# New instruction orders ahead of and behind the loop, on all five queues of a cross-attention and FP4 feed-forward kernel

## The chip, the cores and the metric

The kernel runs on the 8 cores of one Trainium2 chip. Each core takes 8 of the 64 sequences of 128 tokens and runs the same program; nothing is exchanged between cores. The metric is the device time in microseconds of the slowest core.

## What is computed

```python
def attention(x, ctx, pos, Wq, Wkv, Wout, bout):        # 32 heads of 16, per sequence of 128 tokens
    q = (x @ Wq).reshape(b, n, 32, 16)
    k, v = split(ctx @ Wkv)
    q, k = apply_axial_rope(q, pos), apply_axial_rope(k, pos)   # sines and cosines of pos * freqs
    w = softmax(einsum('bqhd,bkhd->bhqk', q, k) / 4)
    return einsum('bhqk,bkhd->bqhd', w, v).reshape(b, n, 512) @ Wout + bout

def ffn(x, packed weights, scales):                      # FP4 weights, groups of 128
    gate, up = split(x @ dequant(gate_up).T)             # 1408 each
    y = (silu(gate) * up) @ dequant(down).T
    return y / sqrt(mean(y * y) + 1e-6)

x = x + attention(layernorm(x), ctx_1024, pos, ...)
return x + ffn(layernorm(x), ...)
```

## The kernel before, in words

A tile is one sequence of 128 tokens, so a core has tiles 0 to 7. Attention runs tile by tile; the feed-forward part runs in two chunks of 4 tiles. Every queue (TensorE as PE, VectorE as DVE, ScalarE as ACT, GpSimd as POOL, and SP, which issues all DMAs) has its order written out by hand as a list of calls to small helpers, each of which waits on semaphores and issues a few instructions. An engine works through its list strictly in order. The lists have four parts: a prologue (tiles 0 to 2 are prepared, tile 0 is attended), a loop `for t in range(1, 5)`, a transition (tiles 5 to 7, the unpacking of the down weights, the first seven rounds of the feed-forward part), and `rounds(...)`, which writes the rest of the feed-forward part.

What the helpers do, as far as the prediction speaks of them (n is a tile, u one of its 8 units of four heads):

- Loads on SP: `load_x`, `load_ctx`, `load_piece` (packed FP4 weights); `spread_k(n)` (6 DMAs) and `spread_q(n)` (3 DMAs) copy the transposed keys and queries into `kstack` and `qstack`, from which the scores are made.
- Start on DVE: `stats`, `mean_variance`, then `normalise(n)` (L759, writes `kr` from x), `angles()` (L706 to L729, 18 small instructions of 16 or 64 columns). On POOL `rstd(n)` (L252, L254), `set_zeros(kstack)` (L273, a memset of 4096 columns), `set_values()` (L292, two memsets of 1024 columns, L295). On ACT `sine_tables()` (an activation table load and L375 to L378), and `weight_high`, which rounds a part of a weight (L394); its remainder is made on DVE for K and Q (L735, L742), on POOL for V and Wout (`value_weight_low`, L281; `out_weight_low`, L287).
- Per tile on PE: `x_transpose`, `ctx_transpose`, `q_project` (12 matmuls into bank misc_c, may be split in two), `k_project` and `v_project` (6 each into misc_a), `q_transpose`, `k_transpose`; `scores(n, u)` (L1165), `e_transpose`, `values`; `out_transpose`, `attn_transpose`, `out_project`. Between two of them ACT copies the rounded part out of the bank (`x_hi`, `ctx_hi`, `q_hi`, `k_hi`) and DVE the remainder (`x_lo`, `ctx_lo`, `q_lo`, `k_lo`).
- Rope: DVE `rope_q(n)` and `rope_k(n)` (L800, L803, two products each), then POOL `rope_add_q` (L269) and `rope_add_k` (L264). Both use one scratch, `sine_products`, so `rope_k(n)` waits for the add of `rope_q(n)` from tile 1 on. The normalised x of the next tile (`normalise`) and the rope of k share the buffer `kr`, so `x_transpose(n+1)` waits also for the transposition of the q of tile n and its remainder (`q_lo(n)`, L786).
- Softmax: DVE `maxima(n, u)` (L827) writes the shift, ACT `exps(n, u)` (L444) the exponentials. `scores(n, u)` writes the bank that `exps(n, u-2)` has read, and waits for that.
- Unpacking: `unpack(i, steps)` on DVE takes piece i of the FP4 weights apart, nibble by nibble: each step is L66, L68 (tensor_scalar) and L71 (tensor_tensor), 256 columns. `unit_transpose` on PE turns the result, `gu_copy` on ACT or `down_scaled` on DVE writes the weights.

```python
def x_transpose(n):
    pe.wait_ge(sem.xn_done, n + 1)
    wait(pe, sem.qlo_done, n)
...
def scores(n, u):
    ...
    wait(pe, sem.exp_done, U - 1)
...
def rope_k(n):
    dve.wait_ge(sem.k_done, n + 1)
    ...
    if n >= 1:
        dve.wait_ge(sem.qr_done, n + 1)
    rope_products(MA, n, b.kr).then_inc(sem.kmul_done, 1)
```

Of the kernel before, what the change touches and what calls it, by code (L numbers as in the profile page):

```python
# [78 lines left out]
def layer(nc, sem, c, b, tmp, w, ps, f, A_x, A_ctx, A_pos, A_wq, A_wkv, A_wo, A_bout, A_gu, A_gus, A_dn, A_dns, tiles):  # L79
# [61 lines left out]
    with nc.Block() as block:  # L141

        @block.sync
        def _(sp):
# [63 lines left out]
            load_piece(0)  # L208
            load_ctx(1)
            load_x(1)  # L210
            sp.dma_start(tmp.wo[:, :, :], A_wo.rearrange("(k p) n -> p k n", p=P)).then_inc(sem.wo_loaded, 16)
            spread_k(0)
            spread_q(0)
            load_x(4)
            load_x(2)
            load_ctx(3)
            load_piece(1)
            sp.dma_start(b.gu_scale[:, :, :], A_gus).then_inc(sem.gu_scale_loaded, 16)
            sp.dma_start(c.bout[:, :], A_bout.rearrange("(a n) -> a n", a=1).broadcast_to([P, DIM])).then_inc(
                sem.bout_loaded, 16)  # L220
            load_x(3)
            load_ctx(2)
            spread_k(1)
            spread_q(1)
            load_piece(2)
            spread_q(2)
            spread_k(2)
            for t in range(1, 5):
                load_ctx(t + 3)
                if t + 4 < tiles:  # L230
                    load_x(t + 4)
                load_piece(t + 2)
                spread_k(t + 2)
                spread_q(t + 2)
            sp.wait_ge(sem.q_done, tiles)
# [3 lines left out]
            load_piece(7)  # L239
            load_piece(8)  # L240
            spread_q(7)
# [6 lines left out]
        def _(pool):  # L248
# [7 lines left out]
            def add_bias(m):  # L256

                pool.wait_ge(sem.xn_done, m + 1)
# [30 lines left out]
            def set_values():  # L289
# [4 lines left out]
                for v in b.v:  # L294
# [24 lines left out]
            out_weight_low(2)  # L319
            rope_add_q(1)  # L320
            out_weight_low(3)
            rope_add_k(1)
            rstd(2)
            rope_add_q(2)
            pool.wait_ge(sem.bout_loaded, 16)
            add_bias(0)
            rope_add_k(2)
            add_bias(1)
            add_bias(2)
            rstd(3)  # L330
            for t in range(1, 5):
# [3 lines left out]
                rope_add_k(t + 2)  # L335
            add_bias(7)
            norm.rstd(pool, 0)
            rope_add_q(7)
# [3 lines left out]
            f.add_halves(pool, 0, 0, 0)  # L342
            f.add_halves(pool, 0, 0, 1)
            down_low(pool, 2)
            f.add_halves(pool, 0, 1, 0)
            f.h_low(pool, 0, 0)
            down_low(pool, 3)
            f.add_halves(pool, 0, 1, 1)
            f.h_low(pool, 0, 1)
            f.add_halves(pool, 0, 2, 0)  # L350
# [5 lines left out]
            f.h_low(pool, 0, 3)  # L356
            norm.rstd(pool, 1)
            f.add_halves(pool, 0, 4, 1)
            f.add_halves(pool, 0, 5, 0)
            f.h_low(pool, 0, 4)  # L360
# [8 lines left out]
        def _(act):  # L369
# [329 lines left out]
        def _(dve):  # L699
# [1409 lines left out]
```

## Time and profile before

| | us |
|---|---|
| median of 3 runs | 366.59 |
| lowest, highest run | 365.22, 366.78 |
| the profiled execution | 366.54 |
| its span on the slowest core (core 4) | 364.7 |
| spans of all cores | 362.5 to 364.7 |

Busy share of the span on core 4: PE 91%, DVE 75%, ACT 70%, POOL 43%. The span starts at 0; all times in the text are microseconds from there. What lies outside the span in the profiled execution is 366.54 - 364.7 = 1.8 us.
### The profile page before, as it was taken

How to read it: one execution, taken by the hardware profiler on the slowest of the kernel's cores; microseconds unless marked ns; L12 is line 12 of the kernel's file. 1: busy time of each engine (PE TensorE's matmuls, PEld its weight loads, DVE VectorE, ACT ScalarE, POOL GpSimd, SP SyncE). 2: the span in 40 equal slices, each digit the busy share in tenths (PEclk: the TensorE clock that was granted, in tenths of full speed). 3: DMA queues.
4: the chain of work that ended last, by engine and by line, in shares of the span. 5: the costliest groups of instructions: out<-in, count | busy, mean ns of one | idle time of the engine just before them, and what ended most of it. 6: DMA issues, size and time to landing. Idle time of an engine off the chain costs nothing.

```text
span 364.7 us, 6361 instructions; the slowest of 8 cores (362.5 to 364.7 us)
## 1 busy us (share of the span) xinstructions
PE 331.5 (91%) x2172; PEld 261.3 (72%) x2172; DVE 274.9 (75%) x492; ACT 257.0 (70%) x592; POOL 158.3 (43%) x151
## 2 busy tenths in 40 slices
PE   0475897899999999999999998999999999999994
PEld 0344675687877778787787776887888878888873
DVE  3777889599797987988999979866666585655563
ACT  1724496688979898887999887656576676666552
POOL 8059408013040310604002266867556696565643
PEclk9995999699999999999999999999999999999999
DMA  6849688942939659197660000000000020000003
GB/s 173 257 79 121 152 120 99 125 78 52 123 60 126 100 78 125 31 123 182 113 88 1 2 2 0 1 2 0 1 2 0 0 103 15 0 0 3 0 0 115
DMA packets 17455, 24.19 MB, mean 66 GB/s; under 512 B 6416, under 2 KB 7440, under 8 KB 17296
## 3 DMA queue, kind: packets, MB, share of 16 engines
q1 hardware_dynamic: 17424, 23.79, 38.2%
q8 instruction: 17, 0.28, 0.4%
q14 instruction: 14, 0.11, 0.1%
HBM read 9.11 MB, written 2.10 MB: 31 GB/s over the span
## 4 chain that ended last, share of the span: by engine, by line
PE 83%; DVE 9%; POOL 3%; ACT 3%; issue 2%; POOLq 0%; DVEq 0%; ACTq 0%
PE et_ps L1802 8%; PE et_ps L1101 8%; PE scores L1784 7%; PE misc_c L1090 7%; PE scores L1785 7%; PE misc_a L1090 6%; PE misc_b L1090 6%; PE av_ps L1187 6%; PE scores L1165 4%; PE misc_b L1802 4%; PE av_ps L1802 4%; PE misc_a L1784 4%; PE misc_a L1785 4%; PE misc_b L1101 3%; PE misc_c L1101 2%
## 5 line engine op out<-in xcount | busy, mean ns | idle before, releaser
L444 ACT ACTIVATE e<-scores,shift 128x128 f32<-128x128 f32 x256 | 73.5, 394 | 8.3 <-DVE shift L827 6.5
L1594 POOL TENSOR_TENSOR part<-part 128x512 f32<-128x512 f32 x43 | 57.8, 1345 | 29.1 <-DVE part L1713 29.0
L1713 DVE SCALAR_TENSOR_TENSOR part<-scores,gu_scale_columns,part 128x512 f32<-128x512 f32 x58 | 43.3, 748 | 27.7 <-ACT part L1652 27.2
L1652 ACT ACTIVATE part<-scores,gu_scale_columns 128x512 f32<-128x512 f32 x58 | 39.9, 687 | 29.9 <-PE scores L1785 29.9
L1784 PE MATMUL scores<-zT,w_gu 128*128 128x512 f32 x116 | 46.5, 401 | 1.5 <-DVE part L1713 1.5
L269 POOL TENSOR_TENSOR qr<-qr,sine_products 128x512 f32<-128x512 f32 x8 | 10.2, 1279 | 84.7 <-DVE sine_products L803 84.7
L827 DVE TENSOR_REDUCE shift<-scores 128x4 f32<-128x512 f32 x64 | 43.5, 685 | 3.0 <-PE scores L1165 2.9
L1785 PE MATMUL scores<-zT,w_gu 128*128 128x512 f32 x116 | 45.3, 390 | 0.0
L453 ACT ACTIVATE et<-et_ps 128x512 f32<-128x512 f32 x64 | 39.5, 625 | 6.6 <-PE et_ps L1101 5.3
L1101 PE MATMUL et_ps<-ident,e 128*128 128x128 f32 x256 | 40.6, 282 | 0.0
L1601 POOL TENSOR_TENSOR h<-part,h 128x512 fp32r<-128x512 f32 x21 | 27.5, 1309 | 25.8 <-ACT h L1672 25.8
L1802 PE MATMUL et_ps<-w_dn,h 128*128 128x512 f32 x132 | 36.7, 390 | 0.0
L1101 PEld LDWEIGHTS et_ps<-ident,e 128*128 128x128 f32 x256 | 29.3, 143 | 5.6 <-issue 3.8
L1165 PE MATMUL scores<-kstack,qstack 96*128 96x256 f32 x128 | 29.8, 316 | 3.8 <-ACT e L444 3.3
L1713 DVE SCALAR_TENSOR_TENSOR part<-misc_a,gu_scale_columns,part 128x512 f32<-128x512 f32 x28 | 21.0, 749 | 14.7 <-ACT part L1652 13.3
L1090 PE MATMUL misc_a<-wkv,cT 128*128 128x512 f32 x96 | 28.7, 438 | 3.7 <-DVE wkv L735 3.4
L1652 ACT ACTIVATE part<-misc_a,gu_scale_columns 128x512 f32<-128x512 f32 x30 | 20.6, 688 | 16.0 <-PE misc_a L1785 16.0
L1090 PE MATMUL misc_c<-wq,xT 128*128 128x512 f32 x96 | 28.7, 438 | 1.4 <-DVE wq L742 1.4
L1802 PEld LDWEIGHTS et_ps<-w_dn,h 128*128 128x128 f32 x132 | 24.8, 188 | 5.3
L1784 PEld LDWEIGHTS scores<-zT,w_gu 128*128 128x128 f32 x116 | 21.8, 188 | 7.5 <-DVE part L1713 2.8
L1187 PE MATMUL av_ps<-et,v 128*32 128x128 f32 x512 | 26.7, 288 | 0.2 <-ACT avT L460 0.2
L1165 PEld LDWEIGHTS scores<-kstack,qstack 96*128 96x128 f32 x128 | 20.6, 192 | 7.4 <-ACT e L444 4.8
(141 smaller groups left out, 700.7 us busy)
## 6 DMA issues: line engine op xcount, KB each, us to landing
kstack<-kT SPq DMA_DIRECT2D x48, 128.0 KB, 4.6
qstack<-qT SPq DMA_DIRECT2D x24, 256.0 KB, 7.1
x_all<-in_x SPq DMA_DIRECT2D x8, 256.0 KB, 6.4
out<-x_all SPq DMA_DIRECT2D x8, 256.0 KB, 2.0
dn_scale<-in_L_ffn_down_scales SPq DMA_DIRECT2D x1, 1408.0 KB, 7.2
ctx<-in_ctx SPq DMA_DIRECT2D x8, 128.0 KB, 7.7
wkv_raw<-in_L_xattn_Wkv SPq DMA_DIRECT2D x2, 512.0 KB, 8.4
wq_raw<-in_L_xattn_Wq SPq DMA_DIRECT2D x1, 1024.0 KB, 9.7
```

The lines of the kernel that those rows point to most:

```text
L444: last = act.activation(b.e[u % 2][:, i * P:(i + 1) * P], S[u % 2][:, i * P:(i + 1) * P], ACT.Exp, bias=b.shift[u % 2][:, i:i + 1])
L827: dve.tensor_reduce(b.shift[u % 2][:, :], S[u % 2][:, :].rearrange("p (h k) -> p h k", k=P), AX.X, ALU.max, negate=True).then_inc(sem.shif ...
L1090: last = nc.tensor.matmul(out, x, m, start=(i == 0), stop=(i == len(pairs) - 1))
L1101: last = nc.tensor.transpose(bank[:, k * P:(k + 1) * P], src[:, k * P:(k + 1) * P], c.ident[:, :])
L1165: last = nc.tensor.matmul(S[u % 2][:, 2 * P * i:2 * P * (i + 1)], b.qstack[n % 2][:, 2 * u + i, :], b.kstack[n % 2][:, :, 2 * u + i, :], s ...
L1187: last = nc.tensor.matmul(AV[32 * i:32 * i + 32, (u % 4) * P:(u % 4 + 1) * P], b.v[t % 2][:, 4 * u + i, :], b.et[u % 2][:, i * P:(i + 1) * P],
L1594: engine.tensor_tensor(x[:, :], x[:, :], b.part[kind][1][i % RING][:, :], ALU.add).then_inc(sem.up_added if kind else sem.gate_added, 1)
L1652: act.activation(part[:, :], bank[:, :], ACT.Copy, scale=scale).then_inc(sem.act_scaled, 1)
L1713: dve.scalar_tensor_tensor(out=part[:, :], in0=bank[:, :], scalar=scale, in1=part[:, :], op0=ALU.mult, op1=ALU.add).then_inc(sem.dve_scale ...
L1784: self.nc.tensor.matmul(bank[:, :], w.gu[:, g, column:column + P], zT[1][:, g, :], start=True, stop=False)
L1785: self.nc.tensor.matmul(bank[:, :], w.gu[:, g, column:column + P], zT[0][:, g, :], start=False, stop=True).then_inc(sem.product_done, 1)
L1802: last = self.nc.tensor.matmul(self.ps.y[j][:, :], b.h[a][k % RING][:, j * P:(j + 1) * P], w.dn[x][:, k, :], start=(k == 0 and (a, x) == ( ...
```

## The change

The body of the loop is as it was, and so is every helper, but for one thing: the wait for `bout_loaded` has gone from POOL's list into `add_bias(0)`. All else is order. In the prologue and in the transition the calls stand in another order on all five queues. No instruction is added or taken away by the source, apart from a table load of ACT that the compiler places: with `sine_tables()` at the head of ACT's list one load ahead of it serves the first part, where there were two (one ahead of the first copy, one ahead of the sines).

```diff
 SP
             load_x(0)
+            load_ctx(0)
             sp.dma_start(tmp.pos[:, :, :], A_pos).then_inc(sem.pos_loaded, 16)
-            load_ctx(0)
...
             load_piece(0)
+            load_x(1)
             load_ctx(1)
-            load_x(1)
...
             spread_q(0)
-            load_x(4)
             load_x(2)
-            load_ctx(3)
+            load_x(3)
             load_piece(1)
...
             spread_k(1)
             spread_q(1)
+            load_x(4)
             load_piece(2)
 POOL
+            rstd(0)
             set_zeros(b.kstack[0])
-            rstd(0)
             set_values()
             rope_add_k(0)
+            value_weight_low(0)
+            value_weight_low(1)
             rstd(1)
             rope_add_q(0)
-            value_weight_low(0)
-            value_weight_low(1)
+            set_zeros(b.kstack[1])
             out_weight_low(0)
-            set_zeros(b.kstack[1])
+            rope_add_q(1)
             out_weight_low(1)
+            rope_add_k(1)
...
 ACT
+            sine_tables()
             ctx_hi(0)
+            x_hi(0)
             weight_high(K_PARTS[0])
-            x_hi(0)
             weight_high(K_PARTS[1])
-            sine_tables()
             weight_high(Q_PARTS[0], SOFTMAX_SCALE)
...
 DVE
             stats(0)
             mean_variance(0)
+            angles()
             normalise(0)
-            angles()
...
             rope_k(0)
+            unpack(0, (0,))
             stats(1)
             mean_variance(1)
-            unpack(0, (0,))
+            k_lo(0)
             rope_q(0)
-            k_lo(0)
+            unpack(0, (1,))
             normalise(1)
-            unpack(0, (1,))
             q_lo(0)
+            ctx_lo(1)
             x_lo(1)
-            unpack(0, (2, 3))
-            ctx_lo(1)
+            unpack(0, (2,))
             rope_q(1)
+            unpack(0, (3,))
+            rope_k(1)
             maxima(0, 0)
-            rope_k(1)
             maxima(0, 1)
...
             maxima(0, 7)
+            unpack(1, (2,))
             rope_k(2)
-            unpack(1, (2, 3))
             maxima(1, 0)
+            q_lo(2)
             maxima(1, 1)
-            q_lo(2)
+            unpack(1, (3,))
...
+            residual(6)
             down_scaled(2, MC)
+            down_scaled(3, MA)
             unpack(8, (0,))
-            maxima(7, 6)
-            maxima(7, 7)
-            down_scaled(3, MA)
-            residual(6)
+            f.dve_scaled(dve, 0, 0, 0, 1)
             unpack(8, (1,))
-            f.dve_scaled(dve, 0, 0, 0, 1)
...
 PE
             q_project(0, 1)
+            v_project(0)
             q_transpose(0)
+            ctx_transpose(1)
             x_transpose(1)
-            v_project(0)
-            q_project(1, 0)
-            ctx_transpose(1)
-            q_project(1, 1)
             k_project(1)
+            q_project(1)
+            q_transpose(1)
             pe.wait_ge(sem.kstack_set, 1)
             scores(0, 0)
             scores(0, 1)
-            q_transpose(1)
+            k_transpose(1)
+            e_transpose(0, 0)
...
```

POOL at the start, before (`v0` and `v1` are written by `set_values`):

```order
L273 MEMSET kstack0 96x4096
L252 TENSOR_TENSOR rstd<-mv,ln_eps 128x1
L254 TENSOR_TENSOR rstd<-rstd,minus_half 128x1
L292 MEMSET v0 128x1024
L292 MEMSET v1 128x1024
```

and after:

```order
L254 TENSOR_TENSOR rstd<-mv,ln_eps 128x1
L256 TENSOR_TENSOR rstd<-rstd,minus_half 128x1
L277 MEMSET kstack0 96x4096
L296 MEMSET v0 128x1024
L296 MEMSET v1 128x1024
```

The three memsets stand behind the two rstd instructions now. At the same place DVE has the 18 instructions of the angles ahead of `normalise(0)`, which was its third instruction.

POOL a little later, from `rope_add_k(0)` on, before (`wkv1` is the remainder of the V weights, `wo1` that of Wout):

```order
L264 TENSOR_TENSOR kr<-kr,sine_products 128x512
L252 TENSOR_TENSOR rstd<-mv,ln_eps 128x1
L254 TENSOR_TENSOR rstd<-rstd,minus_half 128x1
L269 TENSOR_TENSOR qr<-qr,sine_products 128x512
L281 TENSOR_TENSOR wkv1<-wkv_raw,wkv0 128x512 x2
L287 TENSOR_TENSOR wo1<-wo_raw,wo0 128x512
L273 MEMSET kstack1 96x4096
```

and after:

```order
L268 TENSOR_TENSOR kr<-kr,sine_products 128x512
L285 TENSOR_TENSOR wkv1<-wkv_raw,wkv0 128x512 x2
L254 TENSOR_TENSOR rstd<-mv,ln_eps 128x1
L256 TENSOR_TENSOR rstd<-rstd,minus_half 128x1
L273 TENSOR_TENSOR qr<-qr,sine_products 128x512
L277 MEMSET kstack1 96x4096
L291 TENSOR_TENSOR wo1<-wo_raw,wo0 128x512
```

The second memset stands right behind `rope_add_q(0)`, where three operations of the weights stood between; beside it DVE has `unpack(0, (1,))` and `normalise(1)`, in this order.

PE from `x_transpose(1)` to `k_transpose(1)`, before:

```order
L1090 MATMUL misc_c<-wq0,xT1 128x512 x2
L1111 MATMUL misc_a<-ident,ctx1 128x128 x2
L1090 MATMUL misc_c<-wq0,xT1 128x512 x2
L1090 MATMUL misc_c<-wq0,xT0 128x512 x4
L1090 MATMUL misc_a<-wkv1,cT0 128x512 x2
L1090 MATMUL misc_a<-wkv0,cT1 128x512 x2
L1090 MATMUL misc_a<-wkv0,cT0 128x512 x2
L1165 MATMUL scores0<-kstack0,qstack0 128x256 x2
L1165 MATMUL scores1<-kstack0,qstack0 128x256 x2
L1101 MATMUL misc_c<-ident,qr 128x128 x4
L1165 MATMUL scores0<-kstack0,qstack0 128x256 x2
L1101 MATMUL et_ps0<-ident,e0 128x128 x4
```

and from its Q projection on, after:

```order
L1098 MATMUL misc_a<-wkv0,cT0 128x512 x2
L1098 MATMUL misc_c<-wq1,xT0 128x512 x4
L1098 MATMUL misc_c<-wq0,xT1 128x512 x4
L1098 MATMUL misc_c<-wq0,xT0 128x512 x4
L1109 MATMUL misc_c<-ident,qr 128x128 x4
L1173 MATMUL scores0<-kstack0,qstack0 128x256 x2
L1173 MATMUL scores1<-kstack0,qstack0 128x256 x2
L1109 MATMUL misc_a<-ident,kr 128x128 x4
L1109 MATMUL et_ps0<-ident,e0 128x128 x4
L1236 MATMUL misc_c<-ident16,value 128x128 x8
```

The K projection of tile 1 stood last of the projections, behind that of Q; now the 12 matmuls of Q come last, and the transposition of q (`ident,qr`) stands right behind them, ahead of the first scores. The transposition of k (`misc_a<-ident,kr`) stands ahead of the first `e_transpose` and of `scores(0, 2)`.

DVE on the way into the loop, before:

```order
L800 TENSOR_TENSOR kr<-misc_a,cos 128x512
L803 TENSOR_TENSOR sine_products<-misc_a,sin 128x512
L66 TENSOR_SCALAR value<-packed1 128x256
L68 TENSOR_SCALAR sign<-packed1 128x256
L71 TENSOR_TENSOR value<-value,sign 128x256
L66 TENSOR_SCALAR value<-packed1 128x256
L68 TENSOR_SCALAR sign<-packed1 128x256
L71 TENSOR_TENSOR value<-value,sign 128x256
L827 TENSOR_REDUCE shift0<-scores0 128x4
```

and after:

```order
L832 TENSOR_REDUCE shift1<-scores1 128x4
L66 TENSOR_SCALAR value<-packed1 128x256
L68 TENSOR_SCALAR sign<-packed1 128x256
L71 TENSOR_TENSOR value<-value,sign 128x256
L805 TENSOR_TENSOR kr<-misc_a,cos 128x512
L808 TENSOR_TENSOR sine_products<-misc_a,sin 128x512
L832 TENSOR_REDUCE shift0<-scores0 128x4
L791 TENSOR_TENSOR qT<-misc_c,qT 128x512
L832 TENSOR_REDUCE shift1<-scores1 128x4
```

Two steps of unpacking stood between `rope_k(2)` and `maxima(1, 0)`, whose exponentials `scores(1, 2)` waits for; now one stands ahead of `rope_k(2)` and the other behind `maxima(1, 1)`.

## Rows read from the trace of the kernel before

**Rows 1.** page, part 2: the granted clock in 40 slices of 9.1 us, in tenths:

```profile
PEclk9995999699999999999999999999999999999999
```

**Rows 2.** windows by stage: start, end, length, busy us and instructions of each engine, clock, DMA:

```profile
0.00:62.55 62.55, 39.68 (x224) 29.33 (x224) 46.97 (x87) 33.77 (x79) 32.55 (x39) 0.92 0.76 142
62.55:70.40 7.85, 5.02 (x35) 3.50 (x36) 5.29 (x11) 5.33 (x16) 1.29 (x2) 0.57 0.97 139
70.40:158.00 87.60, 87.60 (x758) 68.95 (x758) 74.30 (x149) 74.29 (x208) 19.43 (x21) 1.00 0.63 88
158.00:206.40 48.40, 47.84 (x450) 37.85 (x448) 44.84 (x92) 44.19 (x127) 8.54 (x6) 1.00 0.52 88
206.40:226.00 19.60, 18.55 (x126) 13.78 (x123) 15.53 (x30) 16.24 (x26) 11.14 (x7) 1.00 0.00 1
```

**Rows 3.** timeline of DVE at the start: start, length, line, operation, idle before it:

```profile
5.04 0.18 DVE L753 BATCH_NORM_AGGREGATE mv<-bn 128x2 f32<-128x6 f32 x1
6.45 2.04 DVE L759 TENSOR_SCALAR kr<-x_all,mv,rstd 128x512 f32<-128x512 f32 x1 [1.22 <-POOL rstd L254]
8.41 0.39 DVE L706 TENSOR_SCALAR ang<-pos 128x16 f32<-128x16 f32 x4
...
10.60 0.42 DVE L768 TENSOR_TENSOR cT<-misc_a,cT 128x256 fp32r<-128x256 f32 x1
```

**Rows 4.** timeline of POOL: the memsets, and the weights ahead of the second:

```profile
2.12 3.51 POOL L273 MEMSET kstack<- 96x4096 uint32 x1
...
6.36 1.85 POOL L292 MEMSET v<- 128x1024 f32 x2
...
26.18 2.77 POOL L281 TENSOR_TENSOR wkv<-wkv_raw,wkv 128x512 fp32r<-128x512 f32 x2
...
30.16 3.52 POOL L273 MEMSET kstack<- 96x4096 uint32 x1
```

**Rows 5.** line L759, all of its instructions: shortest, median, longest in ns:

```profile
L759 DVE TENSOR_SCALAR kr<-x_all,mv,rstd x8: 538/548/2039, 6.4 to 153.5; 128x512 f32<-128x512 f32 x8
```

**Rows 6.** timeline of ACT: the second table load, and the Q weights:

```profile
12.11 1.28 ACT L375 ACT_TABLE_LOAD   x1
...
14.64 2.17 ACT L394 ACTIVATE wq<-wq_raw 128x512 fp32r<-128x512 f32 x4
```

**Rows 7.** chain that ended last, to 75 us: start, length, what:

```profile
17.84 2.93 PE misc_c L1090 x6
...
26.50 1.41 DVE value L66
...
29.13 1.57 DVE value L71
...
31.37 1.09 PE misc_c L1101 x4
...
40.07 1.28 POOL qr L269
...
44.16 0.67 PE misc_a L1101 x4
...
46.23 1.66 PE misc_a L1090 x6
...
59.97 1.65 DVE value L71
```

**Rows 8.** windows of PE alone: length, busy, granted clock, DMA share, GB/s:

```profile
36.00:37.00 1.00, 1.00 (x5) 0.84 1.06 115
...
64.00:65.00 1.00, 0.00 (x0) 0.50 1.07 125
...
71.00:72.00 1.00, 1.00 (x7) 1.00 1.06 127
```

**Rows 9.** timeline of PE: the two longest waits behind 50 us, ahead of the last rounds:

```profile
65.38 0.80 PE L1165 MATMUL scores<-kstack,qstack 96*128 96x256 f32 x2 [2.83 <-ACT e L444]
...
222.37 0.50 PE L1784 MATMUL scores<-zT,w_gu 128*128 128x512 f32 x1 [1.05 <-DVE part L1713]
```

More of the change, by code:

```diff
@@ L256, in add_bias @@
             def add_bias(m):
+                if m == 0:
+                    pool.wait_ge(sem.bout_loaded, 16)
                 pool.wait_ge(sem.xn_done, m + 1)
@@ L906, in _ @@
             k_lo(1)
+            maxima(0, 2)
             normalise(2)
@@ L971, in _ @@
+            maxima(5, 6)
+            rope_q(7)
+            ctx_lo(7)
+            maxima(5, 7)
             divide(4, 1)
             norm.mean_variance(dve, 0)
-            maxima(5, 5)
-            ctx_lo(7)
-            rope_q(7)
-            maxima(5, 6)
+            rope_k(7)
+            maxima(6, 0)
+            maxima(6, 1)
             attn_lo(4)
-            rope_k(7)
-            maxima(5, 7)
             unpack(6, (1,))
-            maxima(6, 0)
+            dve.wait_ge(sem.qT_done, tiles)
@@ L982, in _ @@
+            norm.normalise(dve, 0, 0)
+            maxima(6, 2)
+            maxima(6, 3)
+            k_lo(7)
+            q_lo(7)
             unpack(6, (2,))
-            maxima(6, 1)
+            residual(4)
+            maxima(6, 4)
+            dve.wait_ge(sem.kT_done, tiles)
+            norm.normalise(dve, 0, 1)
             unpack(6, (3,))
-            maxima(6, 2)
-            k_lo(7)
-            maxima(6, 3)
-            residual(4)
-            q_lo(7)
-            norm.normalise(dve, 0, 0)
@@ L991, in _ @@
-            maxima(6, 4)
-            norm.normalise(dve, 0, 1)
-            divide(5, 0)
-            norm.normalise(dve, 0, 2)
-            maxima(6, 5)
-            divide(5, 1)
-            down_scaled(0, MA)
-            norm.low(dve, 0, 0, 0)
-            maxima(6, 6)
-            attn_lo(5)
-            unpack(7, (0,))
-            maxima(6, 7)
-            norm.low(dve, 0, 0, 1)
+            maxima(6, 5)
+            divide(5, 0)
+            norm.low(dve, 0, 0, 0)
+            divide(5, 1)
@@ L1004, in _ @@
+            maxima(6, 6)
+            down_scaled(0, MA)
+            attn_lo(5)
+            maxima(6, 7)
+            unpack(7, (0,))
+            norm.low(dve, 0, 0, 1)
+            unpack(7, (1,))
+            norm.normalise(dve, 0, 2)
+            maxima(7, 0)
+            maxima(7, 1)
+            residual(5)
             down_scaled(1, MA)
+            maxima(7, 2)
             norm.normalise(dve, 0, 3)
-            maxima(7, 0)
-            norm.low(dve, 0, 0, 2)
-            unpack(7, (1,))
@@ L1009, in _ @@
-            residual(5)
-            maxima(7, 1)
             divide(6, 0)
-            maxima(7, 2)
-            unpack(7, (2,))
             maxima(7, 3)
             divide(6, 1)
-            unpack(7, (3,))
-            norm.low(dve, 0, 0, 3)
+            norm.low(dve, 0, 0, 2)
             maxima(7, 4)
             attn_lo(6)
+            unpack(7, (2,))
             maxima(7, 5)
+            unpack(7, (3,))
+            maxima(7, 6)
+            norm.low(dve, 0, 0, 3)
+            maxima(7, 7)
@@ L1032, in _ @@
             f.dve_scaled(dve, 0, 0, 1, 1)
-            unpack(8, (3,))
             f.dve_scaled(dve, 0, 0, 1, 3)
@@ L1434, in _ @@
             f.pe_part(pe, 0, 0, 1)
+            e_transpose(7, 7)
             pe.wait_ge(sem.fw_done, 4)
-            for n in range(2, 4):
-                f.pe_part(pe, 0, 0, n)
-            values(7, 4)
-            out_transpose(7, 0)
-            f.pe_part(pe, 0, 0, 4)
-            values(7, 5)
-            e_transpose(7, 7)
-            for n in range(5, 7):
+            for n in range(2, 5):
                 f.pe_part(pe, 0, 0, n)
```

378 lines of the change are left out of this document (189 added, 189 removed).

## The prediction

> **What bounds the kernel now.** I read the clock line of the page first: TensorE runs at its upper level but for slices 3 and 7 (27 to 36 us, 64 to 73 us) and small losses beside them [rows 1]. Then the stages: from 70.4 to 158 us PE is busy all the time, in the transition (158 to 206.4) but for 0.56 us, and in the first seven feed-forward rounds (206.4 to 226) but for 1.05 us [rows 2]. An order can win nothing in the loop and at most 1.6 us in the transition. The room lies ahead of 70.4 us, where PE is busy for 39.7 of 62.55 us and then for 5.0 of 7.85. There the chain of waits [rows 7] runs through DVE and POOL, not PE, and names two knots. One is 26.5 to 31.4: one step of unpacking stands between tile 1's x and `q_lo(0)`, its three instructions take 1.4, 1.2 and 1.6 us beside POOL, and `x_transpose(1)` starts at 31.37. The other is 59.97 to 65.38: the last two steps of piece 1 hold up `maxima(1, 0)`, and `scores(1, 2)` waits 2.83 us for its exponentials [rows 9]. This second wait also costs clock: 0.50 at 64 us, back to 1.00 at 71 us [rows 8]. From 65.38 to about 70.1 PE does at the lower level what takes 2.4 us at the upper, so 2.3 us more.
>
> **Start: sines early, x late.** Angles take 2.2 us (8.41 to 10.60 [rows 3]). Ahead of `normalise(0)` they could run from 5.22, when the statistics end, and the sines no longer sit between ACT's weights: one table load (1.28 us) and four activations (1.3 us) leave ACT's path to the Q weights [rows 6]. If all ran free, x would be transposed about as early as before (8.6) and the Q projection would start some 2.5 us earlier than 17.84 [rows 7].
>
> It doesn't run free, I think. `normalise(0)` took 2.04 us, the median of its kind is 0.55 [rows 5]. It stood beside the two memsets of v, 6.36 to 8.21, and ended at 8.49: it was held over both and was not let in between them [rows 3, 4]. Now the memset of kstack (3.51 us) stands there too. POOL's rstd ends at about 6.1, the three memsets run to 6.1 + 3.5 + 1.85 = 11.45. The last four angle instructions are of the same kind as `normalise` (tensor_scalar on SBUF) and reach the memset at 6.95, so they wait; `normalise(0)` waits whether they do or not. It ends at about 12.4 and `x_transpose(0)` starts at 12.5, not 8.63: +3.9 us.
>
> The Trainium skill (SBUF — State Buffer, "SBUF: two separate sides") says that DVE and GpSimd share one pair of ports under an exclusive lock, held for a whole instruction. By that, DVE would get in after the first memset, at 9.6 us, and the sum below would be 1.9 us less. The row on `normalise(0)` shows more than one instruction of waiting, so I keep the longer one and make the shorter a rival.
>
> From there, with the traced lengths: sines 12.0 to 13.4, `x_hi(0)` 13.7, K weights 14.2 and 14.7, Q weights 15.25 to 17.4 (before 14.64 to 16.81 [rows 6]). The 2.6 us saved on ACT pay for most of the 3.9. K projection 16.3 to 19.2, Q projection from 19.0: +1.2 on 17.84. DVE's K rope 19.25 to 20.5. Now `unpack(0, (0,))` stands beside `rope_add_k(0)` and `value_weight_low(0)`: each of its steps after the first waits for one POOL operation of 1.3 to 1.4 us, as in the first knot; 20.5 to 24.0, 3.5 us for the 1.7 that it took alone. Statistics 0.9, `k_lo(0)` 0.6: `rope_q(0)` starts at 25.4 and ends at 26.6, +1.8.
>
> **Second memset.** POOL adds q from 26.7 to 28.1 and goes straight into the second memset of 3.52 us [rows 4]; before, nothing of DVE that a memset could hold stood beside it. Beside it come `unpack(0, (1,))`, whose L68 waits for the add, and `normalise(1)`. If L68 gets in ahead of the memset, only `normalise(1)` is held, to 31.7, and `x_transpose(1)` starts at 32.4. If the memset wins, L68 ends at 31.9, L71 behind a weight operation at 33.5, and `x_transpose(1)` starts at 34.7. No row tells which: bounds +1.0 and +3.3 on 31.37. I take 33.5, +2.1, the middle. PE meanwhile gets through `v_project(0)`, which costs nothing extra.
>
> **Tile 1 on PE.** From `x_transpose(1)` to the end of the Q projection is 7.4 us: 0.75 for the transposition, 2.7 for K, 12 matmuls of which the first three are at the lower level (0.45 us each), as before, when the clock came back at about 36.3, with PE at work since 31.37 [rows 7, 8] and nine at 0.27. Then PE has nothing: `rope_q(1)` on DVE 1.3 and the add on POOL 1.3 [rows 7] leave it idle for 2.7 to 3.0 us. Before, the K projection and two units of scores filled that, and 0.6 was left. Behind it `unpack(0, (3,))` stands ahead of `rope_k(1)`, again beside POOL (3.7 us), and POOL has a weight operation ahead of its add: `k_transpose(1)` 7.6 us after the end of the Q projection, with some 1.0 us of PE work in it. So 33.5 + 7.4 + 7.6 = 48.5 against 44.16 [rows 7], and `scores(0, 2)` and an `e_transpose` (0.7 us), which were done by then, are not: PE is **5.0 us** behind. With 6 of 7.6 us idle I expect the lower level again, and as long a stretch of it behind the gap as before behind 31.37 and 65.38, 4.9 us at half rate: 2.4 us of work lost, **+2.4**. Small waits between 44.8 and 46.23 (0.3) are gone: **-0.3**.
>
> **Into the loop.** From `v_project(1)` on (46.23 before [rows 7]) PE has the same work in other order. `maxima(1, 0)` stands behind `rope_k(2)` alone, one step of unpacking has room while PE projects K. Exponentials of tile 1's first unit end about when `scores(1, 2)` is reached: the wait of 2.83 goes [rows 9], and so do the 2.3 to 2.5 us of low clock: **-5.3**. Late next is `k_transpose(2)`: POOL now has the bias of tile 2 (1.3) ahead of that add; I count 0.9, less the 0.6 of small waits that stood here: **+0.3**. The keys and queries of tile 1 are spread 3 to 4 us later, and land about 1 us before they are asked for. ACT has 15 us of work there to PE's 17, and does not bound it.
>
> Prologue: 5.0 + 2.4 - 0.3 + 0.3 - 5.3 = **+2.1**, from +1.0 to +3.3 by the memset.
>
> **Transition.** The wait of 1.05 at 222.4 is for DVE [rows 9], which had three more unpacking steps and a `down_scaled` ahead of its parts of round 1; two steps and a `down_scaled` move behind it now. I give that half of the 1.6 us, rounded down: **-0.7**, with bounds -1.6 and +1.5 (ACT and DVE are busy for 91 and 93% of 158 to 206.4, so a bad neighbour there shows). The loop and the last rounds keep their order; cost nothing, and nothing covers a shift in them. SP's and the other moves are waits on loads that landed long ago.
>
> Sum against the profiled execution: 366.54 + 2.1 - 0.7 = **368.0**; it stands within 0.05 of the median. That is 0.4% slower.
>
> **Rivals.**
> 1. A memset holds DVE for no more than its own length, DVE gets in at 9.6. All up to the second memset is 1.9 us earlier, and 1.9 less in the sum: 366.1. For it: each unpacking step beside tensor_tensor waited for one operation only [rows 7]. Against: the 2.04.
> 2. The clock stays up through the gaps of tile 1, or the gaps are filled: -2.4, 365.6. Against: before, the clock fell in the gap of 2.83 us after 62.55 [rows 8].
> 3. Memsets don't hold these instructions at all (the 2.04 had another cause). `x_transpose(0)` at 8.6, Q projection at 15.3, `x_transpose(1)` near 28.5 instead of 33.5: -5.0, 363.0. All eight cores show the same 2.04 there, hence little weight.
> 4. Slower: the second memset wins over L68. `x_transpose(1)` at 34.7, +1.2 on my middle: 369.2, and with a transition that turns bad 371. It decides when POOL's memset is issued, at 28.1, with DVE already waiting.
> 5. The plan does what it means to on the way in but a new knot there eats it (a wait of 1 to 2 us for `rope_k(2)`, so that the clock falls as before): +2.5, 370.5.
>
> **Chances.** My own case 0.38, of which about 0.2 lies within 0.5% and the rest above; rival 1 0.14, rival 2 0.12, rival 3 0.08, rival 4 0.16, rival 5 0.12. The cases' own spread, from the transition, is 1.5 us either way. A measurement of this kernel can tell about 0.5% (1.8 us) from no change. Below 364.8: rival 3, a third of rival 2, a fifth of rival 1, a little of my own: 0.26. Above 368.4: rivals 4 and 5, four tenths of my own: 0.41. Between: 0.33. The likeliest case alone spans 366.5 to 369.5; the range with the rivals is 363.0 to 371.5.
>
> **What would show it.** `normalise(0)` (L764 after) of 4 to 6 us, ending past 12, and `x_transpose(0)` at 12.5: the start. An L764 or L68 of 3 us or more between 27 and 35. `x_transpose(1)` at 32.4 or 34.7. Two gaps on PE of about 3 us each around 41 to 48, a clock of 0.50 in them, and none at 65 to 70. `scores(1, 2)` with no wait. PE's loop as dense as before, and no wait of 1 us at the first rounds. I am wrong in the first step if x is transposed before 10 us, and in the whole if the loop starts much earlier than before.

## The result and the profile after

| | before | after |
|---|---|---|
| median of all 13 runs, us | 366.56 | 366.1 |
| median of those that the ratio uses | 366.56 | 365.65 |
| the profiled execution | 366.54 | 365.96 |
| its slowest core (4 in both), span | 364.7 | 364.2 |
| `x_transpose(3)`, in the loop, starts | 72.15 | 73.44 |
| last row of PE's timeline starts | 358.58 | 358.15 |

The ratio is 0.9976, 95% interval 0.9967 to 0.9985: 0.24% or 0.9 us faster. In 5 of the 13 runs of the changed kernel, and in one of four of `second_memset_late` below, the cores of one die show a lower granted clock and the time is 376 to 406 us; these slow runs are left out of every ratio and of every other median here. I had forecast 0.4% slower. Less was lost ahead of the loop than I had reckoned, and more was won behind it.

The clock line of the page after, which answers to [rows 1], then the windows of [rows 2] on core 4:

```profile
PEclk9998869999999999999999999999999999999999
```

```profile
0.00:62.55 62.55, 33.29 (x181) 26.17 (x182) 46.94 (x81) 27.77 (x66) 28.32 (x36) 0.89 0.67 133
62.55:70.40 7.85, 6.75 (x68) 5.10 (x65) 7.36 (x15) 7.23 (x23) 4.75 (x5) 1.00 0.85 129
...
158.00:206.40 48.40, 47.12 (x456) 38.99 (x455) 44.17 (x90) 45.39 (x130) 8.65 (x6) 1.00 0.61 91
206.40:226.00 19.60, 18.75 (x123) 13.90 (x121) 17.71 (x33) 14.39 (x25) 9.12 (x7) 1.00 0.00 1
```

PE is busy for 6.4 us less ahead of 62.55 and for 1.7 us more in the next 7.85. In the transition and the first rounds it is idle for longer than before (1.28 and 0.85 us, against 0.56 and 1.05), and yet this stretch ends sooner.

DVE after, the timeline; the first two rows answer to [rows 3]:

```profile
5.73 3.96 DVE L711 TENSOR_SCALAR ang<-pos 128x16 f32<-128x16 f32 x4 [1.37 <-DMA pos<-in_fside_BxSx]
...
12.21 0.54 DVE L764 TENSOR_SCALAR kr<-x_all,mv,rstd 128x512 f32<-128x512 f32 x1
...
26.57 4.81 DVE L68 TENSOR_SCALAR sign<-packed 128x256 uint32<-128x256 uint32 x1
31.41 1.58 DVE L71 TENSOR_TENSOR value<-value,sign 128x256 uint32<-128x256 uint32 x1
32.84 0.53 DVE L764 TENSOR_SCALAR kr<-x_all,mv,rstd 128x512 f32<-128x512 f32 x1
```

POOL beside it, which answers to [rows 4]:

```profile
5.22 3.51 POOL L277 MEMSET kstack<- 96x4096 uint32 x1
8.67 1.92 POOL L296 MEMSET v<- 128x1024 f32 x2
...
26.51 1.27 POOL L273 TENSOR_TENSOR qr<-qr,sine_products 128x512 f32<-128x512 f32 x1 [0.78 <-DVE sine_products L808]
27.72 3.51 POOL L277 MEMSET kstack<- 96x4096 uint32 x1
```

The four small instructions of L711, 0.39 us before, take 3.96 us. They are held over the long memset (5.22 to 8.73) and over the first of the two of v behind it, and end at 9.69, so the angles end at 12.3 instead of some 7.9 (5.73 and the 2.2 us that they took before). In tile 1 L68 waits over the addition of q and, without a gap, over the memset behind it: 4.81 us. On this core `normalise` itself (L764) is held neither time, since it stands behind an instruction that was.

Not every core goes this way. On core 2 L68 got in between the addition (26.78 to 28.06) and the memset, which then took 28.00 to 31.65, and `normalise(1)` was held instead:

```profile
26.84 1.36 DVE L68 TENSOR_SCALAR sign<-packed 128x256 uint32<-128x256 uint32 x1
...
29.67 2.27 DVE L764 TENSOR_SCALAR kr<-x_all,mv,rstd 128x512 f32<-128x512 f32 x1
```

`x_transpose(1)` starts at 32.67 there, for which the prediction had 32.4. The other seven cores show 4.8 us for L68. In `new_prologue` and `first_memsets_late` below, which have the same place, it is 15 cores of 16. So either can win, and mostly the memset does.

PE after, timeline and two windows of 1 us (busy, clock):

```profile
12.80 1.12 PE L1109 MATMUL misc_c<-ident,kr 128*128 128x128 f32 x4 [8.19 <-DVE kr L764]
...
19.26 1.62 PE L1098 MATMUL misc_c<-wq,xT 128*128 128x512 f32 x6
...
34.11 1.08 PE L1109 MATMUL misc_c<-ident,kr 128*128 128x128 f32 x4 [5.40 <-DVE qT L791]
...
37.55 4.00 PE L1098 MATMUL misc_c<-wq,xT 128*128 128x512 f32 x12
44.27 0.66 PE L1109 MATMUL misc_c<-ident,qr 128*128 128x128 f32 x4 [2.72 <-POOL qr L273]
...
48.50 1.12 PE L1109 MATMUL misc_a<-ident,kr 128*128 128x128 f32 x4 [3.10 <-POOL kr L268]
...
65.66 0.47 PE L1173 MATMUL scores<-kstack,qstack 96*128 96x256 f32 x2 [0.51 <-DMA qstack<-qT]
...
67.44 0.66 PE L1109 MATMUL misc_a<-ident,kr 128*128 128x128 f32 x4 [0.52 <-POOL kr L268]
...
68.29 0.50 PE L1173 MATMUL scores<-kstack,qstack 96*128 96x256 f32 x2
```

```profile
49.00:50.00 1.00, 1.00 (x6) 1.00 (x5) 0.67 (x2) 0.35 (x1) 1.00 (x2) 0.50 0.00 0
54.00:55.00 1.00, 1.00 (x9) 0.82 (x7) 0.63 (x2) 0.34 (x1) 0.38 (x1) 1.00 1.12 127
```

Both gaps of tile 1 are there (2.72 and 3.10), the clock is at its lower level behind them and back by 54, and `scores(1, 2)` at 68.29 waits for nothing. From there on the surprise is in the sum. From `x_transpose(3)` to the last instruction of PE it takes 358.15 - 73.44 = 284.7 us, before 286.4: 1.7 us less, though its shown waits are 0.8 us more (2.63 against 1.81).

I charged every PE row with the distance to the next start, less the idle time shown there, and summed by kind, over that stretch of core 4:

| us | before | after | new_transition | pairs_in_loop |
|---|---|---|---|---|
| waits shown | 1.81 | 2.63 | 2.64 | 1.80 |
| `scores` | 18.13 | 17.36 | 17.38 | 19.10 |
| `values` | 19.34 | 18.45 | 18.45 | 18.37 |
| `e_transpose` | 24.91 | 24.60 | 24.57 | 23.68 |
| other transpositions | 20.65 | 20.10 | 20.08 | 19.91 |
| projections | 52.87 | 52.71 | 52.70 | 52.57 |
| `unit_transpose` | 6.01 | 6.17 | 6.20 | 5.89 |
| feed-forward products, down | 142.71 | 142.69 | 142.72 | 142.76 |

The same instructions in another order take 2.5 us less of PE's busy time. A busy engine was not a full one.

### The profile page after: what moved, and what is told of

Its sections match the earlier page's. It is cut to its first block, busy times and chain, and to the rows that moved or that the text cites. A ratio compares the mean times of both kernels' runs of the same rounds, so it can differ in the third digit from the quotient of the medians.

```text
span 364.2 us, 6361 instructions; the slowest of 8 cores (360.3 to 364.2 us)
## 1 busy us (share of the span) xinstructions
PE 325.8 (89%) x2172; PEld 260.4 (71%) x2172; DVE 278.2 (76%) x492; ACT 254.8 (70%) x591; POOL 158.2 (43%) x151
## 4 chain that ended last, share of the span: by engine, by line
PE 78%; DVE 10%; DMA 4%; issue 3%; SPq 2%; POOL 1%; ACT 1%; POOLq 0%; DVEq 0%; ACTq 0%
PE et_ps L1808 8%; PE et_ps L1109 7%; PE scores L1790 7%; PE misc_b L1098 7%; PE scores L1791 7%; PE misc_a L1098 6%; PE av_ps L1195 5%; PE misc_c L1098 5%; PE misc_a L1790 4%; PE scores L1173 4%; PE misc_b L1808 4%; PE av_ps L1808 4%; PE misc_a L1791 3%; PE misc_b L1109 3%; DMA qstack<-qT 3%
## 5 line engine op out<-in xcount | busy, mean ns | idle before, releaser
L1600 POOL TENSOR_TENSOR part<-part 128x512 f32<-128x512 f32 x43 | 58.8, 1368 | 24.9 <-DVE part L1719 24.9
L458 ACT ACTIVATE et<-et_ps 128x512 f32<-128x512 f32 x64 | 38.7, 628 | 5.6 <-PE et_ps L1109 5.4
L71 DVE TENSOR_TENSOR value<-value,sign 128x256 uint32<-128x256 uint32 (+2 forms) x36 | 27.5, 764 | 1.2
L1098 PE MATMUL misc_c<-wq,xT 128*128 128x512 f32 x96 | 26.8, 418 | 0.0
L1098 PE MATMUL misc_b<-wo,aT 128*128 128x512 f32 x96 | 25.8, 406 | 0.0
```

The lines of the kernel that those rows point to most:

```text
L458: act.activation(b.et[u % 2][:, :], ET[u % 2][:, :], ACT.Copy).then_inc(sem.et_copied, 1)
L1098: last = nc.tensor.matmul(out, x, m, start=(i == 0), stop=(i == len(pairs) - 1))
L1600: engine.tensor_tensor(x[:, :], x[:, :], b.part[kind][1][i % RING][:, :], ALU.add).then_inc(sem.up_added if kind else sem.gate_added, 1)
```

## The experiments

**The two halves apart.** `new_transition` has the changed lists from behind the loop on in the kernel before, `new_prologue` those ahead of the loop. The first on PE, cut short:

```diff
             values(4, 6)
-            e_transpose(5, 0)
             values(4, 7)
+            e_transpose(5, 0)
...
             values(5, 0)
+            values(5, 1)
```

> Prologue and loop of before, transition of after, on all queues. Theory P (what lies outside the waits: the change puts 12 instead of 5 units of values of the transition side by side on PE, and each joined unit costs about 0.28 us less): the whole gain of the transition, -1.7 to -2.0 us against before, so 364.6 or a ratio of 0.995. Rival W (only waits that the page shows could go, 1.6 us at most, my forecast 0.7): -0.7, ratio 0.998.

> Prologue of after, loop and transition of before. Both traces had this part cost: x of tile 3 is transposed 1.3 us later on core 4 after the change and 0.9 us later in the mean over the cores. Expected +0.9 to +1.5 us against before, ratio 1.003; my forecast had +2.1 (1.006).

Measured: `new_transition` 365.13 us, ratio 0.9956 (0.9943 to 0.9968), `new_prologue` 367.83 us, 1.003 (1.002 to 1.0041). So the transition wins 1.6 us and the prologue loses 1.1. Together that is -0.5 us, and the whole change gives -0.9; the intervals, some 0.4 us either way for each, cover the difference. The transition alone has the whole difference of the table above.

**Is it the neighbours on PE?** In the kernel before, a unit of `values` (8 matmuls that write 32 rows each) stands mostly alone between two other kinds. Its timeline, and that of `pairs_in_loop` at the same place:

```profile
76.59 0.60 PE L1101 MATMUL et_ps<-ident,e 128*128 128x128 f32 x4
77.12 0.42 PE L1187 MATMUL av_ps<-et,v 128*32 128x128 f32 x8
77.48 0.44 PE L1111 MATMUL misc_a<-ident,ctx 128*128 128x128 f32 x2
```

```profile
79.64 0.65 PE L1187 MATMUL av_ps<-et,v 128*32 128x128 f32 x16
80.22 0.66 PE L1101 MATMUL et_ps<-ident,e 128*128 128x128 f32 x4
```

One unit takes 0.36 us start to start, this pair 0.58, not 0.72. The changed transition joins 12 pairs where 5 were joined. `pairs_in_loop` joins four pairs in each of the four rounds of the loop, and nothing else:

```diff
                 values(p, 6)
-                e_transpose(t, 1)
                 values(p, 7)
+                e_transpose(t, 1)
...
                 values(t, 0)
+                values(t, 1)
...
                 values(t, 2)
+                values(t, 3)
...
                 values(t, 4)
-                e_transpose(t, 7)
                 values(t, 5)
+                e_transpose(t, 7)
```

`pairs_in_transition` is the kernel before with the same done to its transition alone, PE's list only. It has 13 pairs where the kernel before has 5 (the expectation says 12), and otherwise its order is not that of the changed kernel.

> Before, with nothing changed but PE's order in the loop: four joined pairs of values in each of the 4 iterations, 16 joined units, where there was none. PE is busy all the time there by the page. Theory P: 16 times 0.28, -4.5 us, ratio 0.988. Rival W: a stretch without waits has nothing to win, 0 or a loss where PE now waits for a copy of ACT.

> Before, with nothing changed but PE's order in the transition: 7 units of values stand right behind their neighbour (12 joined instead of 5). Theory P: 7 times 0.28, -2.0 us, ratio 0.9945. Rival W: no wait of the transition is touched but by chance, so 0, between -0.3 and +0.5.

`pairs_in_loop`: 364.02 us, 0.9929 (0.9917 to 0.9941). It wins 2.7 us where the loop had no wait to win; I had expected 4.5. By the table above PE's busy time shrinks by 2.3 us, about 0.15 us for each of 16 pairs. So the effect is real and can be had by itself. But only 1.0 us of it stands in the rows of `values`: of the 15 pairs of that stretch 11 take 0.57 or 0.58 us, the four ahead of `out_transpose` 0.72 to 0.90. Another 1.2 us are won at `e_transpose`, which in the kernel before takes 0.53 to 0.59 us start to start where `values` comes next and 0.35 to 0.44 elsewhere, and `scores` gives 1.0 back. `pairs_in_transition`: 369.9 us, 1.0091 (1.0077 to 1.0105), a miss. Its busy parts shrank by 1.4 us (0.17 for each of the 8 new pairs), but waits grew by 3.9:

```profile
162.22 0.43 PE L1187 MATMUL av_ps<-et,v 128*32 128x128 f32 x8 [1.63 <-ACT et L453]
...
190.82 0.63 PE L1521 MATMUL misc_c<-ident,qr 128*128 128x128 f32 x4 [0.74 <-DVE zT L1533]
...
195.99 0.42 PE L1187 MATMUL av_ps<-et,v 128*32 128x128 f32 x8 [0.73 <-ACT et L453]
```

A unit of `values` that comes earlier needs its copy by ACT (L453) earlier. The changed kernel moves ACT's list along with PE's and has the pairs without these waits. Seven more pairs at 0.15 us would make 1.05 of its 2.5 us; the rest must lie in other neighbours (`scores` next to `scores` and the like), which no run takes apart. That moving ACT's list is what keeps the waits away is argued, not shown: no run moves ACT's list alone.

**Do the memsets cost what the rows say?** One wait on POOL ahead of a memset lets DVE through first: `first_memsets_late` has the upper, `second_memset_late` the lower, `both_memsets_late` both, in the changed kernel.

```diff
             rstd(0)
+            pool.wait_ge(sem.xn_done, 1)
             set_zeros(b.kstack[0])
...
             rope_add_q(0)
+            pool.wait_ge(sem.xn_done, 2)
             set_zeros(b.kstack[1])
```

> After, and POOL waits for normalise(0) ahead of its first memset, so that no memset stands beside the angles and normalise(0). Theory M (a memset of POOL holds every tensor_scalar of DVE, and back to back memsets hold it to their end): normalise(0) ends at 8.5 instead of 12.7, x of tile 0 is transposed at 8.6 instead of 12.8, the Q projection starts near 15.5 instead of 19.3, x of tile 1 at about 30 instead of 34.1, and 3 to 4 us of it reach the end: 362 to 363. Rival (the data of the angles came late, or the four ACT lookups, set the start): x of tile 0 later than 10, less than 1 us at the end. The remainders of the K weights (two SBUF inputs) stand beside the memsets here: if these hold them too, they take over 2 us instead of 0.68.

> After, and POOL waits for normalise(1) ahead of the second kstack memset. Theory M: the L68 of unpack(0, 1) takes 1.4 us instead of 4.8, x of tile 1 is transposed near 30.0 instead of 34.1 (then q_hi(0) at 29.1 and q_lo(0) are last), 3.5 to 4 us of it reach the end: 362 to 362.5. Rival (what is won is given back at the gaps of tile 1, or at the queries' DMA, for which scores(1, 0) already waits 0.5 us): 1 us or less.

> After with both waits on POOL. Theory M: x of tile 1 near 26, 6 to 8 us at the end, 358.5 to 360. Rival (another thing bounds the way into the loop soon: DMAs, ACT): 2 to 4 us, as one of the two alone gives.

Measured 363.14 us (0.99, 0.9879 to 0.9922), 360.57 (0.9865, 0.9818 to 0.9912; three runs of 360.09, 360.57 and 364.35) and 357.67 (0.9754, 0.9736 to 0.9771). By the ratios that is 2.8, 4.1 and 8.1 us less than the changed kernel; the ranges stated for the times (362 to 363, 362 to 362.5, 358.5 to 360) are missed by 0.1, 1.4 and 0.8 us. On core 4 `first_memsets_late` has `x_transpose(0)` at 7.91 and `x_transpose(1)` at 29.94; `second_memset_late` has L68 at 1.37 us and `x_transpose(1)` at 29.92, all near theory M. The start of `both_memsets_late`, DVE, POOL and PE on core 4:

```profile
4.89 0.41 DVE L713 TENSOR_SCALAR ang<-pos 128x16 f32<-128x16 f32 x4 [0.55 <-DMA pos<-in_fside_BxSx]
...
7.08 0.54 DVE L766 TENSOR_SCALAR kr<-x_all,mv,rstd 128x512 f32<-128x512 f32 x1
...
10.06 1.28 DVE L742 TENSOR_TENSOR wkv<-wkv_raw,wkv 128x512 fp32r<-128x512 f32 x2
```

```profile
7.68 3.51 POOL L277 MEMSET kstack<- 96x4096 uint32 x1 [2.41 <-DVE kr L766]
```

```profile
7.67 1.12 PE L1111 MATMUL misc_c<-ident,kr 128*128 128x128 f32 x4 [3.16 <-DVE kr L766]
...
24.86 1.09 PE L1111 MATMUL misc_c<-ident,kr 128*128 128x128 f32 x4 [1.29 <-DVE qT L793]
```

`x_transpose(0)` starts 5.1 us earlier than in the changed kernel, `x_transpose(1)` 9.3 (4.7 and 7.3 in the mean over the cores), and no wait of PE ahead of 40 us leads back to a memset. So the new order ahead of the loop is good once the two waits stand in it: `both_memsets_late` is 2.0% below `new_transition`, which has the old one. The old order with such waits was not run; in it the memsets held only `normalise(0)`, by 1.5 us [rows 5].

**The knot at tile 2 by itself.** `knot_in_before` is the kernel before with the unpacking around `rope_k(2)` as in the changed one; `q_lo(2)` moves ahead of `maxima(1, 1)` as there, which the expectation doesn't name:

```diff
+            unpack(1, (2,))
             rope_k(2)
-            unpack(1, (2, 3))
             maxima(1, 0)
-            maxima(1, 1)
             q_lo(2)
+            maxima(1, 1)
+            unpack(1, (3,))
```

> The kernel before with one edit on DVE alone: of the two steps of unpacking between rope_k(2) and maxima(1, 0) one goes ahead of rope_k(2), the other behind maxima(1, 1), as in the changed kernel. My term of the prediction (-5.3: the wait of 2.83 us of scores(1, 2) and 2.3 to 2.5 us of the lower clock behind it) by itself: 366.6 - 5.3 = 361.3 us, granted clock 1.00 from 62.55 to 70.4. The rival: PE was short of other things there too (its wait is only the last of several), so that another wait of 1 to 2 us takes its place (k_transpose(2), or the stacked keys of tile 2) and the clock falls all the same: 363.5 to 365 us.

363.73 us, 0.9923 (0.9898 to 0.9947): 2.8 us by the ratio, inside the rival's 363.5 to 365. Its PE on core 4, and the window of [rows 2] there:

```profile
60.42 0.66 PE L1102 MATMUL misc_a<-ident,kr 128*128 128x128 f32 x4 [1.37 <-POOL kr L264]
63.28 0.50 PE L1166 MATMUL scores<-kstack,qstack 96*128 96x256 f32 x2 [0.73 <-ACT e L444]
64.37 0.62 PE L1229 MATMUL misc_c<-ident,value 128*128 128x128 f16 x8 [0.59 <-DVE value L71]
```

```profile
62.55:70.40 7.85, 6.53 (x68) 4.98 (x68) 5.74 (x14) 7.04 (x20) 1.07 (x3) 1.00 1.06 126
```

PE waits for 2.9 us between 50 and 72, against 3.4 before (2.83 [rows 9] and 0.57 of small ones): these three, 2.69 us together, stand for the one of 2.83. But the clock stays at 1.00 where it was 0.57 [rows 2]. From `x_transpose(2)` to `x_transpose(3)` it takes 21.56 us instead of 24.43. Of these 2.9 us 0.5 are waits, so 2.4 are the clock. The rival of the expectation had the time and the new wait right and the clock wrong.

**The gap of tile 1.** `k_first_at_tile_1` is `both_memsets_late` with `rope_k(1)` and its addition ahead of an unpacking step and of a weight:

```diff
 DVE
             rope_q(1)
-            unpack(0, (3,))
             rope_k(1)
+            unpack(0, (3,))
             maxima(0, 0)
 POOL
             rope_add_q(1)
-            out_weight_low(1)
             rope_add_k(1)
+            out_weight_low(1)
```

> both_memsets_late with two moves at tile 1: unpack(0, (3,)) goes from ahead of rope_k(1) to behind it on DVE, out_weight_low(1) from ahead of rope_add_k(1) to behind it on POOL. On core 6 rope_k(1) started at 37.53 and would start at 34.5; k_transpose(1) at 37.1 instead of 40.19, with 0.0 to 0.2 us of its gap of 3.07 left. If the gap costs its length alone and nothing is late behind it: -3.0, 354.7 us. If the clock that fell in the two gaps (my term of +2.4, half rate for some 5 us) stays up as well: -4 to -5, 353 to 354 us. If the moved step is late for unit_transpose(0) and maxima(0, 0), whose exponentials scores(0, 2) waits for: a new wait of 1 to 2 us, 355.5 to 356.5 us.

A miss: 359.61 us, 1.9 slower than `both_memsets_late`, worse than all three. On its slowest core (5), DVE, then PE:

```profile
36.67 0.69 DVE L807 TENSOR_TENSOR kr<-misc_a,cos 128x512 f32<-128x512 f32 x1 [1.47 <-POOL qr L273]
...
40.92 1.27 DVE L834 TENSOR_REDUCE shift<-scores 128x4 f32<-128x512 f32 x2
```

```profile
39.36 1.11 PE L1111 MATMUL misc_a<-ident,kr 128*128 128x128 f32 x4 [1.63 <-POOL kr L268]
42.82 1.12 PE L1111 MATMUL et_ps<-ident,e 128*128 128x128 f32 x4 [2.35 <-ACT e L451]
```

I had let `rope_k(1)` start right behind `rope_q(1)`. It can't: it writes the scratch that POOL's addition of q still reads, so it waits 1.47 us, the step had filled that, and now the step delays `maxima(0, 0)`. A gap of 3.1 us became two of 1.6 and 2.35, and the clock was low for longer (the fifth to seventh slice of the page show 6, 7 and 9 tenths there, 6, 9 and 9 in `both_memsets_late`). The third case of the expectation named the wait and had it too short. The waits of tile 1 are 6.7 us together, 5.8 in `both_memsets_late`.

**The best of both.** `both_late_loop_pairs` is `both_memsets_late` with the pairs of `pairs_in_loop`.

> As both_memsets_late, and in PE's loop the four joined pairs of values per iteration. Joined pairs gave 2.4 us there by themselves (0.15 us each); in the loop PE has no waits, so it should add up: 2.4 us under both_memsets_late.

357.43 us (356.39 to 359.37), 0.9753 (0.9728 to 0.9778): next to nothing. Up to `x_transpose(7)` the gain is there (from `x_transpose(3)` 83.9 us instead of 86.3 on core 6), then seven cores lose most of it. On core 6, PE and the DMA queues of 176 to 177 us:

```profile
176.72 0.64 PE L1197 MATMUL av_ps<-et,v 128*32 128x128 f32 x14
179.15 0.62 PE L1197 MATMUL av_ps<-et,v 128*32 128x128 f32 x2 [1.78 <-issue]
```

```profile
q1 hardware_dynamic: 392, 0.07, 90.0%
q8 instruction: 1, 0.02, 10.7%
```

PE stops in the midst of one call, where no semaphore is. The transfer of a block of 0.02 MB of a queue named instruction starts at 176.2 and takes 1.7 us (10.7% of 16 engines' microsecond), and PE goes on 3.0 us behind that start. On the seven cores that stop, the block starts between 173.5 and 176.2 and PE goes on 3.0 to 3.2 us later, after a stop of 0.68 to 1.78 us, each time ahead of the same matmul. On core 4 the block starts at 167.6, on the cores of `both_memsets_late` at 165.5 to 171.6, and PE doesn't stop. The Trainium skill (Runtime: NRT & Kernel Launch, "Instruction fetch mechanics") says that an engine's instructions are streamed in blocks of 16 KiB by a DMA queue of its own, a cost that is mostly hidden; the size agrees, and here it wasn't hidden. With the pairs the copies of the keys and queries of tile 7 are issued about 3.6 us earlier on core 6 (162.5 instead of 166.1) and, as I read it, come ahead of the block. `loop_pairs_spread_q_held` holds the queries' copies, three of the nine DMAs, back:

```diff
             spread_k(7)
+            sp.wait_ge(sem.exp_done, 52)
             spread_q(7)
             load_piece(8)
```

> both_late_loop_pairs with one wait more on SP: spread_q(7) is issued only once exps(6, 3) is done (some 168 us on core 6, before at 166.35). In both_late_loop_pairs seven of the eight cores show PE waiting for nothing that the profile shows, 0.7 to 1.8 us in the midst of one values call near 177 to 179 (core 4, which started the spreads of tile 7 latest, shows none), and there a block of the queue named instruction, 16 KB, lands at 174 to 176, on core 4 and in both_memsets_late at 167 to 168. If PE waits there for its own instructions, which queue behind the copies of keys and queries, the block lands by 170 us, the wait is gone on all cores and with it the waits of ACT and DVE for PE behind it: 357.4 - 1.8 = 355.6 us. If the copies of keys alone are enough to hold the block, or the wait is another thing: no change, 357.4 us, or a wait of 1 us for the queries at scores(7, 0), 358 us.

355.11 us (354.97 to 355.38), 0.968 (0.9665 to 0.9694): the fastest kernel of this study, 3.2% faster than before. The same place on core 6, and the queues from 172 to 173 us:

```profile
175.86 0.64 PE L1198 MATMUL av_ps<-et,v 128*32 128x128 f32 x16
176.43 0.66 PE L1112 MATMUL et_ps<-ident,e 128*128 128x128 f32 x4
```

```profile
q1 hardware_dynamic: 72, 0.11, 99.9%
q8 instruction: 1, 0.02, 10.6%
```

The block starts at 172.8, 3.3 us earlier, though PE is only 0.9 us ahead here. I had said by 170 us, and that holds on two cores; on the other six it starts between 171.6 and 174.6, only just in time: on cores 0, 2 and 4 the 16 matmuls of that call take 0.90 instead of 0.64 us. That delaying the copies brings the block forward and takes the stop away, on all eight cores, is shown. That the block holds PE's instructions is read from the even distance of 3 us and from the stop ahead of the same matmul on seven cores; besides, on every core of every run of this case the last four blocks of that queue start within 8 instructions of the same four places of PE's list, about 255 instructions apart. No row names its engine.

## Why the prediction was wrong

Its sum was +2.1 ahead of the loop and -0.7 behind it. Core 4 shows +1.3 (73.44 against 72.15) and -1.7; over all cores the mean of the first is +0.8, and the two halves run alone gave +1.1 and -1.6. It took both misses to turn the sign: had only one of the two terms missed (+2.1 - 1.6, or +1.1 - 0.7), the kernel would have come out 0.4 to 0.5 us slower. The numbers of rivals 1 and 2, 366.1 and 365.6, lie beside the measured time by luck, for their mechanisms did not set it.

- **The step that failed: "An order can win nothing in the loop and at most 1.6 us in the transition".** I took busy time of PE as fixed work and waits as all that an order can win. The busy share in such rows counts an engine as busy while it changes from one kind of matmul to the next. `pairs_in_loop` won 2.7 us in the loop, where PE was busy for 87.60 of 87.60 us [rows 2]. The term -0.7 for the transition came from the wait of 1.05 us [rows 9]. That wait did go, as I said, but others took its place (0.84 for DVE's x ahead of the first down product, two of 0.6 for the attention's output): as waits the transition lost 0.8. It won 2.5 by its neighbours, so the -0.7 had the right sign by luck and was 1 us too small.
- **The prologue, +2.1, was mis-sized; its mechanisms are there.** Memsets hold DVE beyond their own length: `x_transpose(0)` 12.80 (12.5 said), Q projection 19.26 (19.0), L764 ending past 12. But it is not `normalise(0)` that takes 4 to 6 us; the angles ahead of it do. In tile 1 rival 4's memset won over L68 (4.81 us) on seven cores: `x_transpose(1)` 34.11, above the 33.5 taken and below the 34.7 of its bound. The middle that I took was no outcome at all: it was near one bound or the other, 32.67 on core 2. `k_transpose(1)` came at 48.50, as said, by luck: 0.6 us too late at `x_transpose(1)`, and 7.0 instead of 7.6 from the end of the Q projection. (The parts that I gave for the 7.4 us up to that end add up to 7.2; 7.4 were measured.) The clock is 0.50 at 49 and 1.00 at 54 us; `v_project(1)`, whose six matmuls take 1.8 us from 52.79 on instead of 1.5, has the change in it, some 5 us behind 48.50 (4.9 said). From 48.50 to `x_transpose(3)` it took 24.9 us where my terms give 25.75; two pairs of `values` that now stand together in tile 0 would be 0.3 of the 0.8 at 0.15 us each, and no run shows the rest.
- **The knot, -5.3.** In the changed kernel PE's waits from 50 to 72 us are 1.03 instead of 3.40 and the clock is 1.00, so 2.4 and about 2.4: 4.8, near what I said. By itself the same edit gave 2.8, because `rope_k(2)` behind a step of unpacking then makes PE wait. The term holds only where the rest is late too.
- **Rivals.** 1 (a memset holds no longer than itself) is out on the cores with 3.96 and 4.81 us, though at the second memset core 2 went its way; 3 (not at all) is out. The Trainium skill (SBUF — State Buffer, "SBUF: two separate sides") has a lock held for one instruction; L68 didn't get in between the addition and the memset behind it on seven of eight cores, nor on core 4 L711 between the first memset and the second (it did ahead of the third). So a hold of two GpSimd instructions is seen, none of three. Its other clause, that a DVE operation with two SBUF inputs contends only with a GpSimd one that reads SBUF, the trace bears out for L742, which took 0.64 us each beside the memset of 7.68. L71 on core 2, also with two SBUF inputs, took 1.58 instead of its 0.6 while the memset of 28.00 ran, and that stays open. 2 (the clock stays up) is out by the 0.50 at 49 us. 4 came true in its mechanism, not in its sum, because the transition turned good. 5 did not happen; its knot (1.37 us ahead of `k_transpose(2)`) showed only in `knot_in_before`. Of the chances, the parts named for "below 364.8" make 0.15 and not 0.26, and those for "above 368.4" 0.43 and not 0.41.

## What to carry to other kernels

A window in which TensorE is busy all the time can still be shortened by order: sum start-to-start distances by kind and by what comes next, and look which neighbours cost more; and move the copies that feed it together with it, or waits eat the gain. Put a GpSimd memset behind the VectorE instructions that the path needs, with a wait if the list alone doesn't do it: two such waits were worth 2.2%. When a gain vanishes some 100 us later in a stop that no semaphore explains, look at the DMA queues of that microsecond for a block of instructions behind one's own transfers.

## What the hardware showed that I had not expected

- A pair of `values` units mostly costs 0.58 us start to start, two single ones 0.72, and an `e_transpose` costs 0.53 to 0.59 us ahead of `values` and 0.35 to 0.44 ahead of other kinds. All in all a joined pair saves about 0.15 us.
- DVE tensor_scalar instructions can be held over two consecutive GpSimd instructions: 4.81 us over an addition (1.27) and a memset (3.51) on seven of eight cores, 1.36 on the eighth, where it got in between, while the two tensor_tensor of L742, with two SBUF inputs each, beside a memset of 3.51 took their usual 0.64.
- Most of what the edit at tile 2 gave by itself was clock: 0.5 us of waits less, and 2.4 us from the upper level, in one and the same stretch.
- With a late block of the instruction queue PE stops for up to 1.8 us, until 3.0 to 3.2 us behind the start of its transfer.
